# A recommendation tower on one core: second layer as three products of rounded parts, first bias as a row of the weights, a one-hot ring of three halves, and another start

## The chip, the cores and the metric

The kernel runs as one program on one core of a Trainium2 chip. The metric is the device time of one execution in microseconds (us), from inputs in HBM to the output in HBM. The kernel before took 391.31, 391.81 and 392.46 us in three timed executions. TensorE (PE) multiplies, ScalarE (ACT) and VectorE (DVE) do elementwise work, GpSimd (POOL) issues gathers, SyncE (SP) issues all other DMAs.

## What is computed

For 2048 samples, 26 embedding rows of 128 numbers are looked up and joined by one dense row. The 27 rows of a sample give 351 dot products. These and the dense row go through three layers:

```python
e = jnp.stack([tbl_0[ids[:, 0]], ..., tbl_25[ids[:, 25]]], axis=1)      # 2048 x 26 x 128
combined = jnp.concatenate([e, r_dense_x[:, None, :]], axis=1)          # 2048 x 27 x 128
interact = jnp.einsum('bfd,bgd->bfg', combined, combined)
z = interact[:, TRIU_I, TRIU_J]                                         # 2048 x 351
h = jnp.concatenate([z, r_dense_x], axis=1)                             # 2048 x 479
h = jnp.maximum(h @ W_top1 + b_top1, 0.0)                               # 512
h = jnp.maximum(h @ W_top2 + b_top2, 0.0)                               # 256
y = h @ W_top3                                                          # 2048 x 1
```

## The kernel before

The samples are cut into 16 tiles of 128; two tiles make a superblock (eight of them, s = 0 to 7, with tiles t = 0 and 1). Everything is float32 or a pair of rounded float32 parts (`f32r`, "hi" and "lo") whose products are summed.

Lookups come in three ways. Eight tables of 1000 rows are held in SBUF as `table_hi` and `table_lo` and are looked up by matmul with a one-hot matrix: DVE builds it with eight comparisons per table (`build`, L908), the first four for one half of the table's rows and the other four for the other. `onehot` is a ring of two tables (HOTS = 2). PE (`lookup_part`, L453) multiplies all eight pieces of `table_hi` and then all eight of `table_lo`. The ids that `build` compares are spread over the partitions from DRAM by SP (`spread_ids`, L333 and L336), half of a superblock's tables at a time; DVE shifts them at L900. The other 18 tables come by indirect DMA, one per tile and table, which POOL issues in order (`gather`, L403); part by part PE waits for them (`rows_fill`, L494) and transposes them. For five of the tiles table 9 comes row by row on SP instead (`load_rows`): 40 batches, each a load of 16 row numbers into registers (L359) and 16 DMAs of 512 bytes (L364).

Then for each tile PE multiplies features with themselves (`gram`, L523), ACT copies the results out, DVE transposes and packs them (`pack`, L919 and L927), PE turns them (`z_fill`, L500), ACT and DVE make `zT_hi` and `zT_lo` (L956), and a superblock later come layer 1 (L540 for the dense rows, L546 for z as three `f32r` products), ReLU with bias on ACT (`relu1`, L797), layer 2 (`layer2`, L557, plain float32), and layer 3 on DVE (`layer3`, L963 and L967). The grams of superblock s stand in PE's program between the lookups of superblock s + 1.

The order on each engine is that of the program text, written out in `superblock(s)` for PE, ACT and DVE. The last superblock has an order of its own: its two tiles go through the layers one by one (`tile_layer2`, L600; `tile_layer3`, L991 and L993; `pack_last`). SP's order matters here too: tables, ids, the rows of the first layer's weights (`w1z_raw`, which lie in the buffers `h1` and `h2` until ACT and DVE have split them: `high_w1z`, `low_w1z` at L973), the other weights (L344 to L349), and then for each s and t a dense tile (L311), three or four batches of rows, and the next superblock's ids.

At the start each table is split: ACT rounds it (`table_hi`), PE copies the rounded part to PSUM (`copy_high`, L466; not for table 0), and DVE subtracts (`split`, L1055), once for each table ahead of its `build`.

## Time and profile before

| | |
|---|---|
| timed executions | 391.31, 391.81, 392.46 us |
| profiled execution, its own time | 390.72 us |
| its span, first to last instruction | 388.6 us |
| busy, share of the span | PE 94%, weight loads 90%, DVE 54%, ACT 62%, POOL 71% |
| mean granted TensorE clock | 0.996 of full |
| DMA | 30.24 MB, mean 78 GB/s |

Busy time of PE is that of overlapping matmuls, so it does not say how near PE is to its peak. POOL's 71% counts its indirect DMAs alone and not the time between them. What SP does is not among the busy times at all; its issues are in the timeline of its queue.

### The profile page before, as it was taken

Reading aid. Unit: us, or ns where it says so; the run is one execution under the profiler, and the core shown is the slowest. Engines: PE = TensorE matmul, PEld = TensorE weight load, DVE = VectorE, ACT = ScalarE, POOL = GpSimd, SP = SyncE. Lnnn points to the kernel's source line nnn. Section 1 sums busy time; section 2 is a strip of 40 time slices with the busy share of each in tenths; the row PEclk is TensorE's granted clock in tenths of the full one; section 3 lists DMA queues with packets and bytes.
Section 4 is the critical chain, followed back from the end, with each engine's and each line's share of the span. In section 5 each row is a group of like instructions: output and inputs, shape, how many; then the busy total and the mean of one; then the engine's idle time right before and its main releaser. Section 6 shows DMA issues by size and latency. Waiting matters only on the chain. (4 is left out here: it accounts for less than half of the span.)

```text
span 388.6 us, 9370 instructions
## 1 busy us (share of the span) xinstructions
PE 364.7 (94%) x2924; PEld 348.1 (90%) x2924; DVE 211.0 (54%) x792; ACT 241.0 (62%) x713; POOL 275.8 (71%) x290
## 2 busy tenths in 40 slices
PE   3988989799999999999998999989999998999987
PEld 1978979699899999999897999979999997999885
DVE  7897566614756456453666346463564543840344
ACT  5546678545766676665765566656667666567562
POOL 5777777777777777777777777777777777777400
PEclk9999999989999999999999999999999999999999
DMA  8954612222131322213213132122314214111100
GB/s 228 264 147 110 179 55 84 57 74 71 51 89 52 89 57 63 76 51 67 79 51 91 55 83 58 57 84 55 86 55 89 57 51 94 56 48 57 41 2 1
DMA packets 23434, 30.24 MB, mean 78 GB/s; under 512 B 12722, under 2 KB 16378, under 8 KB 23385
## 3 DMA queue, kind: packets, MB, share of 16 engines
q0 software_dynamic: 9056, 18.56, 18.6%
q1 hardware_dynamic: 14329, 11.09, 10.3%
q8 instruction: 23, 0.38, 0.4%
q14 instruction: 26, 0.21, 0.2%
HBM read 29.59 MB, written 0.05 MB: 76 GB/s over the span
## 5 line engine op out<-in xcount | busy, mean ns | idle before, releaser
L403 POOL DMA_INDIRECT rows<-in_tbl,gather_ids x283 | 275.0, 972 | 88.6 <-issue 86.0
L731 ACT ACTIVATE gram_sb<-gramp 27x104 f32<-27x104 f32 x488 | 121.6, 249 | 72.5 <-PE gramp L523 67.3
L908 DVE TENSOR_SCALAR onehot<-ids_all 125x256 fp32r<-125x256 f16 x512 | 130.2, 315 | 62.9 <-PE lookp L453 58.4
L523 PE MATMUL gramp<-features 128*123 128x104 f32 x992 | 122.7, 269 | 3.3 <-ACT features L731 1.8
L523 PEld LDWEIGHTS gramp<-features 128*123 128x123 f32 x992 | 116.3, 187 | 5.4 <-issue 5.1
L453 PE MATMUL lookp<-onehot,table_hi 125*128 125x256 f32 x512 | 78.9, 295 | 2.7 <-DVE onehot L908 2.7
L453 PE MATMUL lookp<-onehot,table_lo 125*128 125x256 f32 x512 | 75.6, 291 | 0.0
L453 PEld LDWEIGHTS lookp<-onehot,table_hi 125*128 125x128 f32 x512 | 66.9, 193 | 5.8 <-DVE onehot L908 5.1
L453 PEld LDWEIGHTS lookp<-onehot,table_lo 125*128 125x128 f32 x512 | 66.0, 192 | 0.0
L919 DVE STREAM_TRANSPOSE gram_sb<-gram_sb 128x832 f32<-128x832 f32 (+2 forms) x18 | 17.1, 948 | 61.7 <-issue 44.0
L731 ACT ACTIVATE features<-fillp 128x512 f32<-128x512 f32 (+1 forms) x64 | 34.7, 547 | 8.7 <-PE fillp L494 8.2
L731 ACT ACTIVATE features<-gramp 128x512 f32<-128x512 f32 (+2 forms) x36 | 30.6, 851 | 14.7 <-PE gramp L494 10.6
L731 ACT ACTIVATE features<-lookp 128x512 f32<-128x512 f32 x32 | 26.1, 861 | 16.9 <-PE lookp L453 16.6
L494 PE MATMUL fillp<-ident,rows 128*128 128x128 f32 x176 | 30.1, 275 | 1.6 <-DMA rows<-in_tbl,gather_ids 1.2
L557 PE MATMUL mlpp<-w_sb,h 128*128 128x256 f32 x112 | 28.9, 380 | 0.0
L494 PEld LDWEIGHTS fillp<-ident,rows 128*128 128x128 f32 x176 | 21.6, 141 | 5.0 <-ACT features L731 1.5
L797 ACT ACTIVATE h<-mlpp,b_sb 128x256 f32<-128x256 f32 x28 | 11.8, 471 | 22.5 <-PE mlpp L546 22.5
L546 PE MATMUL mlpp<-zT_hi,w1z_hi 126*128 126x256 f32 x84 | 25.0, 298 | 0.0
L546 PE MATMUL mlpp<-zT_lo,w1z_hi 126*128 126x256 f32 x84 | 23.8, 283 | 0.0
L546 PE MATMUL mlpp<-zT_hi,w1z_lo 126*128 126x256 f32 x84 | 23.7, 282 | 0.0
L494 PE MATMUL gramp<-ident,rows 128*128 128x128 f32 x123 | 18.8, 274 | 5.1 <-DMA rows<-in_tbl,gather_ids 4.9
L557 PEld LDWEIGHTS mlpp<-w_sb,h 128*128 128x128 f32 x112 | 19.1, 191 | 1.4
(86 smaller groups left out, 247.8 us busy)
## 6 DMA issues: line engine op xcount, KB each, us to landing
rows_by_row<-in_tbl SPq DMA_DIRECT2D x640, 0.5 KB
rows<-in_tbl,gather_ids POOLq DMA_INDIRECT x283, 2.5
ids_all<-ids_dram SPq DMA_DIRECT2D x8, 250.0 KB
features<-in_tbl SPq DMA_DIRECT2D x4, 448.0 KB
ids_all<-ids_dram SPq DMA_DIRECT2D x12, 125.0 KB
rows<-in_r_dense_x SPq DMA_DIRECT2D x16, 64.0 KB, 4.2
rows<-in_tbl SPq DMA_DIRECT2D x2, 448.0 KB
w_sb<-in_W_top SPq DMA_DIRECT2D x1, 512.0 KB, 5.0
```

Of the source, the lines that this page charges most:

```text
L403: pool.indirect_dma_start(rows[:, t, SLOTS.index(f), :], None, tables[f], bass.IndirectOffsetOnAxis(ap=gather_ids[:, s * 2 + t, f:f + 1], ...
L453: last = pe.matmul(lookp[g % 2][:, j * SB:(j + 1) * SB], table[:, k, c, :], onehot[:, k % HOTS, c, :], start=(half == 0 and c == 0), stop= ...
L494: last = pe.transpose(fillp[bank][:, j * D:(j + 1) * D], src, ident[:, :])
L523: last = pe.matmul(bank[0:GW, q * 4 * GC:(q + 1) * 4 * GC], quad.rearrange("d j f -> d (j f)")[:, 0:GW], quad[:, :, 0:GC], start=True, sto ...
L546: last = pe.matmul(units(n), w[:, c, n * P:(n + 1) * P], zT[:, c, :], start=False, stop=(c == ZC - 1 and w is w1z_lo), skip_group_check=True)
L557: last = pe.matmul(mlpp[:, 0, t * N2:(t + 1) * N2], h1[:, c, t * P:(t + 1) * P], w2_sb[:, c, :], start=(c == 0), stop=(c == N1 // P - 1))
L731: return act.activation(o, i, ACT.Copy)
L797: last = act.activation(h1[:, n, :], mlpp[:, half, n % 2 * SB:(n % 2 + 1) * SB], ACT.Relu, bias=b1_sb[:, n:n + 1])
L908: last = dve.tensor_scalar(onehot[:, k % HOTS, c, :], ids_all[0:RP, g, j, :], float(c), None, ALU.is_equal)
L919: return dve.transpose(gramsT[:, :, :].rearrange("p g f -> p (g f)")[:, flat], grams[:, :, :].rearrange("p g q -> p (g q)")[:, flat])
```

## The change

Layer 2 becomes three `f32r` products: ACT writes `h1` rounded (one activation for a half of the units, where there were two), DVE makes `h1_lo` from PSUM by max and subtract (`low_h1`), and `w2` is split into `w2_hi` (ACT) and `w2_lo` (DVE). The first bias becomes row 126 of the first chunk of `w1z`, against a row of ones in `zT_hi` (and of zeros in `zT_lo`). `w2`, `w3` and `b2` are loaded later: in superblock 1 behind the dense tile of t = 1, once `w1z_lo` is made, since they lie where `w1z_raw` lay (`stage` and `head`). Layer 3 works in place in PSUM, and PE's `next_layer1` waits for its end. The one-hot ring holds three halves of a table instead of two tables, and PE goes through a table half by half, high part and low part of each. At the start ACT drains the ids ahead of table 0, table 0 gets a `copy_high` too, and DVE builds table 0's one-hot ahead of its split; the row of ones is made behind the clearing of `gram_sb`.

```diff
-    HOTS = 2
+    HOTS = 3
-        onehot = sb("onehot", [RP, HOTS, CH, SB], f32r)
+        onehot = sb("onehot", [RP, HOTS, CH // 2, SB], f32r)
@@ SP
             for c, at, row, n in W1Z_RUNS:
                 sp.dma_start(w1z_raw[c][at:at + n, :], w1[row:row + n, :]).then_inc(w1z_loaded, 16)
+            sp.dma_start(w1z_raw[0][ZK:ZK + 1, :], b1.unsqueeze(0)).then_inc(w1z_loaded, 16)
             spread_ids(1, 1)
             sp.dma_start(w1d[:, :], w1[PAIRS:PAIRS + D, :]).then_inc(weights_loaded, 16)
-            (the loads of w2_sb, w3_rows, b1_sb and b2_rows)
@@ SP, in the loop over s and t
                     load_dense(t, s * 2 + t)
+                    if s == 1 and t == 1:
+                        sp.wait_ge(w1z_lo_ready, ZC)
+                        sp.dma_start(w2_raw, w2.rearrange("(c p) n -> p c n", p=P)).then_inc(w2_loaded, 16)
+                        sp.dma_start(w3_rows, bass.AP(w3.tensor, w3.offset, [[0, P], [1, N2]])).then_inc(head_loaded, 16)
+                        sp.dma_start(b2_rows, bass.AP(b2.tensor, b2.offset, [[0, P], [1, N2]])).then_inc(head_loaded, 16)
@@ PE
             def lookup_part(s, k, n):
-                half, c0 = n // 2, n % 2 * (CH // 2)
+                j, half = k - AT[g], n // 2
+                m = (s * NO + k) * 2 + half
+                if n % 2 == 0:
+                    pe.wait_ge(onehot_built, m + 1)
+                table = (table_hi, table_lo)[n % 2]
+                for c in range(CH // 2):
+                    last = pe.matmul(lookp[g % 2][:, j * SB:(j + 1) * SB], table[:, k, half * CH // 2 + c, :],
+                                     onehot[:, m % HOTS, c, :], start=..., stop=...)
-                if n == 3:
+                if n % 2 == 1:
                     last.then_inc(looked_up, 1)
             def layer2(u, t, half):
+                if t == 0:
+                    pe.wait_ge(h1_lo_ready, u * 2 + half + 1)
                 for c in (2 * half, 2 * half + 1):
-                    last = pe.matmul(mlpp[:, 0, t * N2:(t + 1) * N2], h1[:, c, t * P:(t + 1) * P], w2_sb[:, c, :], ...)
+                    for h, w in ((h1, w2_hi), (h1, w2_lo), (h1_lo, w2_hi)):
+                        last = pe.matmul(mlpp[:, 0, t * N2:(t + 1) * N2], h[:, c, t * P:(t + 1) * P], w[:, c, :], ...)
             def next_layer1(u):
-                pe.wait_ge(h2_ready, u + 1)
+                pe.wait_ge(y_ready, u + 1)
@@ DVE
             def build(s, k):
-                if k >= HOTS:
-                    dve.wait_ge(looked_up, s * NO + k - HOTS + 1)
+                for half in range(2):
+                    m = (s * NO + k) * 2 + half
+                    if m >= HOTS:
+                        dve.wait_ge(looked_up, m - HOTS + 1)
+                    (four comparisons, onehot_built + 1)
+            def low_h1(u, half):
+                dve.wait_ge(h1_ready, u * 2 + half + 1)
+                at = slice(2 * half, 2 * half + 2)
+                dve.scalar_tensor_tensor(h1_lo[:, at, :], mlpp[:, half, :].rearrange("p (n k) -> p n k", n=2), 0.0,
+                                         h1[:, at, :], ALU.max, ALU.subtract).then_inc(h1_lo_ready, 1)
@@ DVE, superblock(s), s = 7
                     join_w1z()
+                    low_h1(s - 1, 0)
+                    low_h1(s - 1, 1)
                     pack(s, 0)
                     layer3(s - 1)
+                    tile_low_h1(0, 0)
                     for g in range(1, GP, 2):
                         drain_gram(g)
+                    tile_low_h1(0, 1)
                     pack_last()
                     tile_layer3(0)
+                    tile_low_h1(1, 0)
+                    tile_low_h1(1, 1)
                     tile_layer3(1)
@@ DVE, superblock(s), s < 7
                 build(s + 1, 1)
+                if mlp:
+                    low_h1(s - 1, 0)
+                    low_h1(s - 1, 1)
                 build(s + 1, 2)
+                if s == 1:
+                    low_w2()
@@ DVE, start
+            dve.tensor_scalar(zT_hi[ONES, 0, :], ..., 1.0, None, ALU.add).then_inc(ones_made, 1)
+            dve.tensor_copy(zT_lo[ONES, 0, :], ...).then_inc(ones_made, 1)
-            for k in range(NO):
-                split(k)
-                build(0, k)
+            build(0, 0)
+            split(0)
+            zero_pads(1)
+            for k in range(1, NO):
+                split(k)
+                build(0, k)
+            dve.wait_ge(ids_transposed, 1)
+            zero_pads(0)
```

On SP's queue this is the stretch from the dense first-layer weights (`w1d`) to the first row batch of superblock 1, tile 1, before; `w_sb`, `w_rows`, `b_sb` and `b_rows` are w2, w3, b1 and b2, and `bank_drained0` is PE's and ACT's use of the rows buffer.

```order
L344 DMA w1d<-in_W_top 128x512
L345 DMA w_sb<-in_W_top 128x4x256
L346 DMA w_rows<-in_W_top 128x256
L347 DMA b_sb<-in_b_top 128x4x1
L349 DMA b_rows<-in_b_top 128x256
L311 DMA rows<-in_r_dense_x 128x128 [waits bank_drained0,row_ids_ready]
...
L333 DMA ids_all<-ids_dram 125x1024 [waits onehot_built]
L311 DMA rows<-in_r_dense_x 128x128 [waits bank_drained0]
L359 TENSOR_LOAD row_ids
L364 DMA rows_by_row<-in_tbl 1x512 x16
```

The same stretch of the changed kernel, whose lines have other numbers:

```order
L362 DMA w1d<-in_W_top 128x512
L327 DMA rows<-in_r_dense_x 128x128 [waits bank_drained0,row_ids_ready]
...
L350 DMA ids_all<-ids_dram 125x1024 [waits onehot_built]
L327 DMA rows<-in_r_dense_x 128x128 [waits bank_drained0]
L390 DMA stage<-in_W_top 128x4x256 [waits w1z_lo_ready]
L391 DMA head<-in_W_top 128x256
L392 DMA head<-in_b_top 128x256
L372 TENSOR_LOAD row_ids
L377 DMA rows_by_row<-in_tbl 1x512 x16
```

The loads of w2, w3 and b2 moved from ahead of the first row batches to between the batches, and the first of them now waits for DVE's split of the first-layer weights.

On DVE, this is the start up to the first one-hot of table 0, before (`hi_ready` is ACT's rounded table, `bank_drained0` the drained ids):

```order
L1040 CAST features<-gather_ids 128x2x8 x8
L1042 MEMSET h 128x1024
L1043 MEMSET h 128x512
L1033 MEMSET features 128x128x5
L1045 CAST ident_r<-ident 128x128
L1033 MEMSET features 128x128x5 [waits ids_transposed]
L1055 TENSOR_TENSOR table_lo<-rows,table_hi 125x1024 [waits hi_ready]
L908 TENSOR_SCALAR onehot<-ids_all 125x256 [waits bank_drained0]
```

The same start in the changed kernel, up to the split of table 1:

```order
L1102 TENSOR_SCALAR zT_hi<-gram_sb 31x256 [waits grams_zeroed]
L1103 CAST zT_lo<-gram_sb 31x256
L1106 CAST features<-gather_ids 128x2x8 [waits gather_ids_loaded]
L1106 CAST features<-gather_ids 128x2x8 x8
L1108 CAST ident_r<-ident 128x128
L1109 MEMSET stage 128x1024
L1110 MEMSET head 128x512
L944 TENSOR_SCALAR onehot<-ids_all 125x256 [waits bank_drained0]
...
L1114 TENSOR_TENSOR table_lo<-rows,mlpp 125x1024 [waits hi_copied,onehot_built]
L1096 MEMSET features 128x128x5
L1114 TENSOR_TENSOR table_lo<-rows,mlpp 125x1024 [waits hi_copied]
```

Two small operations stand ahead of the cast of the ids, the first one-hot stands ahead of the first split, and the first split reads its rounded part from PSUM (`mlpp`) instead of SBUF (`table_hi`).

## Rows read from the trace of the kernel before

**Rows 1.** The page, busy us, share of the span and instructions: the row of engines.
```profile
PE 364.7 (94%) x2924; PEld 348.1 (90%) x2924; DVE 211.0 (54%) x792; ACT 241.0 (62%) x713; POOL 275.8 (71%) x290
```

**Rows 2.** Waits: engine, line, waited for: us in total, times, longest.
```profile
POOL rows L403 <- issue: 86.0, 282, 0.3
...
DVE ids_all L900 <- DMA ids_all<-ids_dram: 6.3, 2, 6.1
...
PE gramp L494 <- DMA rows<-in_tbl,gather_ids: 4.9, 3, 2.1
```

**Rows 3.** SP's queue: timeline (start us, us, engine line op), and L359 by source.
```profile
40.35 1.15 SPq L345 DMA_DIRECT2D w_sb<-in_W_top  x1
...
64.03 0.37 SPq L311 DMA_DIRECT2D rows<-in_r_dense_x  x1
65.75 18.57 SPq L364 DMA_DIRECT2D rows_by_row<-in_tbl  x48
...
153.34 2.09 SPq L311 DMA_DIRECT2D rows<-in_r_dense_x  x1
...
322.23 0.95 SPq L336 DMA_DIRECT2D ids_all<-ids_dram  x2
...
L359 SPq TENSOR_LOAD <-row_ids x40: 1147/1233/1302, 43.6 to 315.8; - x40
```

**Rows 4.** Timeline of DVE and PE, superblock 6, tile 1.
```profile
327.79 0.49 DVE L900 TENSOR_SCALAR ids_all<-ids_all,minus_row 125x1024 f16<-125x1024 f16 x1 [6.06 <-DMA ids_all<-ids_dram]
...
329.40 0.74 PE L453 MATMUL lookp<-onehot,table_hi 125*128 125x256 f32 x4 [0.98 <-DVE onehot L908]
...
331.11 1.00 PE L523 MATMUL gramp<-features 128*123 128x104 f32 x8
```

**Rows 5.** Timeline of DVE and PE, superblock 0, tile 1.
```profile
60.41 2.02 DVE L908 TENSOR_SCALAR onehot<-ids_all 125x256 fp32r<-125x256 f16 x8 [2.07 <-PE lookp L453]
62.47 1.90 DVE L973 TENSOR_TENSOR w1z_lo<-h,w1z_hi 126x512 fp32r<-126x512 f32 x3
...
60.92 1.19 PE L453 MATMUL lookp<-onehot,table_hi 125*128 125x256 f32 x8
```

**Rows 6.** Timeline of DVE and PE, the start.
```profile
3.46 0.79 DVE L1040 CAST features<-gather_ids 128x16 f16<-128x16 int32 x9
...
14.58 1.22 DVE L1055 TENSOR_TENSOR table_lo<-features,mlpp 125x1024 fp32r<-125x1024 f32 x1 [1.08 <-PE mlpp L466]
...
31.98 2.12 DVE L908 TENSOR_SCALAR onehot<-ids_all 125x256 fp32r<-125x256 f16 x8
...
34.73 1.12 PE L453 MATMUL lookp<-onehot,table_lo 125*128 125x256 f32 x8
```

**Rows 7.** Timeline of PE, a layer 2 piece and a run of lookups.
```profile
321.11 1.03 PE L557 MATMUL mlpp<-w_sb,h 128*128 128x256 f32 x4
321.98 0.60 PE L494 MATMUL fillp<-ident,rows 128*128 128x128 f32 x4
...
342.00 1.13 PE L453 MATMUL lookp<-onehot,table_lo 125*128 125x256 f32 x8
342.96 0.60 PE L494 MATMUL fillp<-ident,rows 128*128 128x128 f32 x4
```

**Rows 8.** Timeline of POOL and PE (third and last gather, last fill); L403 by source.
```profile
6.87 2.29 POOL L403 DMA_INDIRECT rows<-in_tbl,gather_ids  x1 [0.31 <-issue]
...
364.32 0.94 POOL L403 DMA_INDIRECT rows<-in_tbl,gather_ids  x1 [0.30 <-issue]
...
368.69 0.27 PE L494 MATMUL fillp<-ident,rows 128*128 128x128 f32 x1
...
DMA to landing us min/median/max: 2.4/2.5/3.2
```

**Rows 9.** Timeline of DVE and PE, the last tile.
```profile
378.74 0.38 DVE L919 STREAM_TRANSPOSE gram_sb<-gram_sb 128x192 f32<-128x192 f32 x1
...
379.67 0.27 PE L582 MATMUL gramp<-ident,scratch 128*126 128x128 f32 x1
```

More of the change, by code:

```diff
@@ L164, in dlrm_tower @@
         grams, gramsT = gram_sb[:, 0], gram_sb[:, 1]
[L165 to L170 removed]
+        zT_hi = sb("zT_hi", [ZK + 1, ZC, SB], f32r)
+        zT_lo = sb("zT_lo", [ZK + 1, ZC, SB], f32r)
+        h1 = sb("h1", [P, N1 // P, SB], f32r)
+        h1_lo = sb("h1_lo", [P, N1 // P, SB], f32r)
+        w2_hi = sb("w2_hi", [P, N1 // P, N2], f32r)
+        w2_lo = sb("w2_lo", [P, N1 // P, N2], f32r)
+        stage = sb("stage", [P, N1 // P, N2], fp32)
+        head = sb("head", [P, 2, N2], fp32)
+        w3_rows, b2_rows = head[:, 0], head[:, 1]
+        w1z_stage = [stage[:, 0:2, :], stage[:, 2:4, :], head[:, :, :]]
+        w1z_raw = [w1z_stage[c][z_rows(c)].rearrange("p a b -> p (a b)") for c in range(ZC)]
+        w2_raw = stage[:, :, :]
         y = sb("y", [P, TILES], fp32)
@@ L471, in first_lookup @@
             def first_lookup(k):
-                if k + 1 < NO:
+                if 0 < k < NO - 1:
                     copy_high(k + 1)
                 for n in range(4):
+                    if k == 0 and n == 1:
+                        copy_high(1)
                     lookup_part(0, k, n)
@@ L599, in tile_layer2 @@
                 for c in (2 * half, 2 * half + 1):
-                    last = pe.matmul(tile_h2p[t], h1[:, c, t * P:(t + 1) * P], w2_sb[:, c, :],
-                                     start=(c == 0), stop=(c == N1 // P - 1))
+                    for w in (w2_hi, w2_lo):
+                        pe.matmul(tile_h2p[t], h1[:, c, t * P:(t + 1) * P], w[:, c, :],
+                                  start=(c == 0 and w is w2_hi), stop=False)
+                pe.wait_ge(tile_h1_lo_ready, t * 2 + half + 1)
+                for c in (2 * half, 2 * half + 1):
+                    last = pe.matmul(tile_h2p[t], h1_lo[:, c, t * P:(t + 1) * P], w2_hi[:, c, :],
+                                     start=False, stop=(c == N1 // P - 1))
                 if half == 1:
@@ L707, in _ @@
             pe.wait_ge(ident_made, 1)
-            for g in range(NL):
+            for g in range(NL - 1):
                 ids_fill(0, 0, g)
+            copy_high(0)
+            ids_fill(0, 0, NL - 1)
             for k in range(NO - 2):
@@ L813, in drain_grams @@
                         high_w1z(g)
+                    if s == 1 and t == 0 and g < 2:
+                        high_w2(g)
             def superblock(s, phase):
@@ L878, in _ @@
             act.wait_ge(lo_ready, NO)
+            act.wait_ge(ones_made, 2)
             superblock(0, 0)
```

186 lines of the change are left out of this document (93 added, 93 removed).

## The prediction, made before the changed kernel ran

> **What bounds the kernel now.** I read the page's row of engines first. PE is busy for 94% of the span and everything else for far less [rows 1], so at first sight an edit on PE counts in full. The table of waits corrects that. POOL waits for nothing but its own issue, 282 times of at most 0.3 us: its gathers run back to back, the last of them from 364.32, whatever PE does [rows 2, 8]. PE waits 4.9 us for gathered rows [rows 2], so where it is ahead it meets them. The third view is the timeline of SP's queue, which no busy share shows. From 64.03 on it goes without a gap through dense tiles, ids, 40 loads of row numbers and 640 small DMAs (48 of them in 18.57 us), up to the last spread of ids at 322.23 [rows 3]. That spread is the fourth thing to see: DVE waited 6.06 us for it, until 327.79, and PE then waited for the one-hot until 329.40 [rows 4]. So there are three nearly equal chains (PE, POOL's gathers, SP's queue), and in superblock 6 the queue is the late one. From 331.11 on PE is nearly always busy to the end. I therefore ask what the change does to the time at which PE passes 331.11, and what it does behind that.
>
> **Layer 2.** A piece of layer 2 is two products of 128x256 by float32. It takes 321.98 - 321.11 = 0.87 us [rows 7]. It becomes six `f32r` products. Eight lookups of the same width take 342.96 - 342.00 = 0.96 us, 0.12 each [rows 7], so six take 0.72 and a piece gains 0.15 us. A superblock has four pieces: 0.6 us, and over the seven superblocks with a layer 2 of their own, 4.2 us. Bounds: 0.4 us if a weight load or a change of type between the products costs 0.03 more each, up to 0.8 us if the products keep nearer to what the columns alone need. Taken alone this would be a gain of a full per cent. But six of the seven lie before 329.40, where PE waits for the ids. What they gain, it waits longer. Only superblock 7's counts: -0.6 us.
>
> **SP's queue.** The loads of w2, w3, b1 and b2 leave the place at 40.35 [rows 3], which gives SP about 2 us there. It then comes to the dense tile of superblock 1, tile 1 at 62 instead of 64.03, and there it has to wait for `w1z_lo_ready`. Before, that was at 62.47 + 1.90 = 64.37 [rows 5]. It now comes later by two steps.
>
> First, the ring. In front of `low_w1z` DVE builds table 6. Before, it could start when table 4 had been looked up, at 60.41 [rows 5]. With three halves in the ring, the second half of table 6 has to wait until the first half of table 5 has been looked up. PE now does these eight matmuls where the high ones of table 5 stood, 60.92 to 62.11 [rows 5]. The second half is then built from 62.2 to 63.25 (half of a build of 2.02), and `low_w1z` ends at 65.15: 0.8 us later.
>
> Second, the start. The two operations for the row of ones stand ahead of the casts of the ids, which began at 3.46 [rows 6], and I take 0.75 us for them with the wait for the cleared `gram_sb` (nearest row: a comparison of 256 columns is 2.02 / 8 = 0.25 us [rows 5]; bounds 0.4 and 1.0). The ids go through PE, ACT and PE to DVE, so table 0's one-hot is done 0.75 later than the ids allow and its split waits for a `copy_high` more. Against this, DVE no longer waits 1.08 us at 14.58 [rows 6], and two clearings leave the loop's front. Following DVE through eight rounds of a split (1.22, overlapping by 0.08) and a build (2.07), I get the last build's end at 35.1 instead of 31.98 + 2.12 = 34.10 [rows 6], 1.0 us later. PE then has eight matmuls left (0.96) where it had four and eight (1.44): 0.5 us back. PE enters superblock 0 0.5 us later (bounds -0.5 and +1.2). This is passed on to `w1z_lo_ready`: 65.15 + 0.5 = 65.65.
>
> Then come the three loads. An issue without a full ring costs 0.37 us, as the dense tile's at 64.03; behind other loads w2's took 1.15 [rows 3]. Three cost 1.2 us by the first, 2.3 by the second with its neighbours in proportion, and 3 if the ring fills behind w2's 512 rows as it does behind a spread, where a dense tile's issue took 2.09 [rows 3]. The queue has just stood still for 3 us, so I take 1.5, near the cheap end. The next row-number load starts at 65.65 + 1.5 + 0.05 = 67.2. Before, it started behind the dense tile, at 64.03 + 0.37 + 0.05 = 64.45. **The queue is 2.75 us late** (bounds: 1.2 and 5).
>
> From there to 322.23 it has 37 batches and no wait that could take any of it back: three batches take 18.57 us and one register load of 1.23 more, 6.6 us a batch [rows 3]. So the last spread lands at 327.79 + 2.75 = 330.55.
>
> **What PE sees.** DVE shifts the ids (0.49) and builds half a table (1.03): PE starts at 332.15, where it started at 329.40 [rows 4]. Before, its eight high matmuls lasted to 331.11, 1.71 us, since the second four waited for the second half. Now eight matmuls belong to one half and take 1.03. PE passes what was 331.11 at 333.2, which is +2.1 us = 2.75 - 0.68.
>
> The other spreads are late by the same 2.75, but their DVE waits before were at most 6.3 - 6.1 = 0.2 us in all [rows 2], and from the first layer 2 piece of a tile 1 to its first lookup PE has eight microseconds of its own work, 321.11 to 329.40 [rows 4, 7]. I cost them at nothing; if one of them does break through, it eats the lead that PE loses anyway at 332.
>
> **The rest.** `low_h1` (two a superblock, about 0.65 us each) stands between DVE's builds 1 and 2. PE uses up a half in 1.8 us and DVE makes one in 1.03, so the ring refills: nothing. ACT's one activation for two is off the path: nothing. In the last superblock `next_layer1` waits for the end of layer 3 and not for its first operation: 0.1 us. In the last tile `tile_low_h1(0, 1)` stands between DVE's last drain and `pack_last`, which started at 378.74 [rows 9]. It costs 0.4 us, and PE's turn at 379.67 [rows 9] waits for it. Four pieces of layer 2 give back 0.15 each; two of them end in a hop from ACT over DVE to PE. Sum of the tail: -0.1 us (bounds -0.6 and +0.5).
>
> **Sum**: +2.75 - 0.68 - 0.6 + 0.1 - 0.1 = +1.5 us. The profiled execution took 390.72 us by its own time (span 388.6), so it would take 392.2. The median of the timed ones is 391.81, 1.1 us above that execution, and the same difference on it gives **393.3 us**. What can be told from no change is 0.3%, 1.2 us, so the forecast lies just outside. By the bounds of the queue (1.2 to 5) and of the tail, this case's own range is 391.3 to 395.5.
>
> **Rival 1: the gathers decide, and it is faster.** If SP's queue is not late (`w1z_lo` made before SP comes, or loads that cost nothing), PE's time at 331.11 keeps the same spread but loses 0.68 us by the halves, and 0.6 by layer 2 behind it: -1.3 us, 390.5. If the queue were even early by the 2 us of the moved loads, the gathers are next. The last one starts at 364.32 and lands 2.5 us later, at 366.8, and PE used it at 368.69 [rows 8]: 1.9 us to win, about 389.9. For it: the loads do leave the front. Against: SP's wait stands where `w1z_lo` was made at 64.37 already [rows 5], behind SP's arrival.
>
> Here the third gather bears on it. It took 2.29 us where others take 0.94 [rows 8], and beside it DVE ran the split of table 0. The Trainium skill, page "SBUF — State Buffer", section "SBUF: two separate sides", says that VectorE and GpSimd share one pair of ports, which an operation with two SBUF inputs locks against a GpSimd operation that reads SBUF. The length of the third gather agrees with that. By the rule table 0's split now blocks nothing, since its rounded part comes from PSUM. Without that rule the chain of gathers stays where it is. As a mechanism of this kernel: 2.29 - 0.94 = 1.35 us earlier for every later gather, 3.2 us to win instead of 1.9 and 388.6 us at the best. In my forecast the gathers are not what PE waits for at the end, so the sum is the same by either. Chance of rival 1 in all its forms 0.14, of which the earlier gathers have 0.04.
>
> **Rival 2: slower by more.** SP's ring fills behind w2. The dense issue of 2.09 us behind a spread is what it looks like [rows 3]. It decides from about 4 us of lateness on: then a second spread breaks through too, and it costs 4.5 to 5 - 1.3 = +3.5 us, 395.3. For it: w2 has 512 rows of 1 KB, a spread of two DMAs 1000 rows. Against: the ring is empty when w2 is issued. Chance 0.14.
>
> **Rival 3: the lateness is lost on the way.** The queue lags at 67, but less, by 1.2 to 1.6 us (a start that is no later, loads at 0.37 each). The end is then within 0.3 us of before: 391.8. This is the lower part of the main case. Chance 0.20; the main case without it 0.52.
>
> **How the numbers follow.** Slower by over 0.3% (over 393.0): most of the main case (0.36 of 0.52) and rival 2: 0.50. Within 0.3%: the rest of the main case, rival 3, and 0.02 of rival 1: 0.38. Faster: 0.12. The range that holds it 8 times in 10 leaves out the gathers' best and a full ring with more behind it: 390.4 to 395.6.
>
> **What would show it.** Right: SP's first register load behind the loads of w2, w3 and b2 near 67, the last spread issued near 325; PE's wait for the one-hot in superblock 6, tile 1 grown from 0.98 us [rows 4] to about 4 us in one piece; more PE waits for gathers than 4.9 us; six products of layer 2 in 0.7 us. Wrong: a last spread at 322 or earlier, or a PE that is not waiting at 330. The third gather's length shows the port rule. If `pack_last` does not start 0.4 us later against its drain, the tail term is wrong.

## The result, and the profile after

The changed kernel took 394.14 us (median of nine executions, 392.73 to 395.85), the kernel before, on the same chip, 391.26 us. The ratio is 1.0078, with a 95% interval of 1.0044 to 1.0111: slower, by 1.7 to 4.3 us. The forecast was 393.3 us and slower: +1.5 us, where the medians differ by 2.9 and the two profiled spans by 2.0.

The profiled execution took 392.73 us (span 390.6), 2.0 us more than that of before. It is the fastest of the nine: the others have the same or a lower mean clock (0.986 or 0.987 in five of nine, 0.991 in the rest, the profiled one among them; the profiled execution of before had 0.996). The analysis explains the 2.0 us between the two profiled spans. What the median has on top (0.9 us) is no more than the interval leaves open; the lower clock of five of the nine points to one more slow stretch of the kind described below, but those executions have no trace.

The row of engines says little, as before did [rows 1]: PE's busy time fell by 2 us and the kernel is slower.

```profile
PE 362.5 (93%) x2990; PEld 350.2 (90%) x2990; DVE 221.2 (57%) x814; ACT 237.3 (61%) x697; POOL 275.0 (70%) x290
```

The table of waits does speak (engine, line, waited for: us, times, longest). It answers [rows 2]: DVE waits for spread ids 14.4 us where it was 6.3, in five places, and for gathers PE waits 4.9 + 2.7 where it was 4.9 + 1.2 (the row that stands alone below is that of before).

```profile
POOL rows L421 <- issue: 86.0, 282, 0.3
...
DVE ids_all L936 <- DMA ids_all<-ids_dram: 14.4, 5, 7.5
...
PE gramp L513 <- DMA rows<-in_tbl,gather_ids: 4.9, 3, 3.3
PE lookp L468 <- DVE onehot L944: 2.9, 1, 2.9
...
PE fillp L513 <- DMA rows<-in_tbl,gather_ids: 2.7, 4, 1.0
```
```profile
PE fillp L494 <- DMA rows<-in_tbl,gather_ids: 1.2, 3, 0.7
```

SP's queue (timeline: start us, us, engine line op) answers [rows 3].

```profile
62.77 0.37 SPq L327 DMA_DIRECT2D rows<-in_r_dense_x  x1
66.01 0.40 SPq L390 DMA_DIRECT2D stage<-in_W_top  x1
66.45 0.50 SPq L391 DMA_DIRECT2D head<-in_W_top  x1
66.99 0.43 SPq L392 DMA_DIRECT2D head<-in_b_top  x1
68.77 18.64 SPq L377 DMA_DIRECT2D rows_by_row<-in_tbl  x48
...
156.43 1.76 SPq L327 DMA_DIRECT2D rows<-in_r_dense_x  x1
...
324.30 0.95 SPq L353 DMA_DIRECT2D ids_all<-ids_dram  x2
```

SP comes to the dense tile 1.3 us earlier than before, stands still for 2.86 us until `w1z_lo` is made, issues the three loads in 1.5 us, and its first row batch begins 3.0 us late (68.77 for 65.75). The last spread is only 2.07 us late (322.23 before); why is taken up behind the experiments.

Then DVE and PE in superblock 6, tile 1, against [rows 4]:

```profile
329.47 0.53 DVE L936 TENSOR_SCALAR ids_all<-ids_all,minus_row 125x1024 f16<-125x1024 f16 x1 [7.54 <-DMA ids_all<-ids_dram]
...
331.05 0.74 PE L468 MATMUL lookp<-onehot,table_hi 125*128 125x256 f32 x4 [2.87 <-DVE onehot L944]
331.62 0.64 PE L468 MATMUL lookp<-onehot,table_lo 125*128 125x256 f32 x4
332.10 1.75 PE L542 MATMUL gramp<-features 128*123 128x104 f32 x8
333.55 1.20 PE L468 MATMUL lookp<-onehot,table_hi 125*128 125x256 f32 x4
334.55 1.05 PE L468 MATMUL lookp<-onehot,table_lo 125*128 125x256 f32 x4
335.40 1.10 PE L542 MATMUL gramp<-features 128*123 128x104 f32 x8
```

PE starts 1.65 us late and comes to the gram, which was at 331.11, 0.99 us late. The gram there is the surprise: eight gram products took 1.00 us before and take 1.75 here, four lookups 1.20 for 0.72. The view by stretches (us, then busy time of PE, weight loads, DVE, ACT, POOL, the granted clock, DMA share, GB/s) shows why, before and after:

```profile
331.00:336.00 5.00, 5.00 (x47) 5.00 (x46) 4.86 (x20) 2.21 (x9) 3.78 (x5) 1.00 0.15 44
```
```profile
331.00:336.00 5.00, 4.95 (x29) 4.96 (x30) 4.84 (x17) 0.99 (x4) 3.78 (x5) 0.66 0.20 56
```

The granted clock is full in the first and 0.66 on average in the second: from 332.2 to 335.6 it stood at 1.2 GHz instead of 2.4. Ahead of it PE had waited 2.87 us. Two periods of lookups and a gram (331.05 to 336.27) took 5.22 us.

Superblock 7 and the tail, against [rows 8, 9]:

```profile
363.70 0.60 PE L513 MATMUL fillp<-ident,rows 128*128 128x128 f32 x4
...
368.63 0.71 PE L586 MATMUL mlpp<-scratch,w1d 128*128 128x128 f32 x4 [0.36 <-DVE mlpp L1013]
...
370.95 0.27 PE L513 MATMUL fillp<-ident,rows 128*128 128x128 f32 x1
...
382.11 0.33 PE L604 MATMUL gramp<-ident,scratch 128*126 128x128 f32 x1 [0.17 <-DVE scratch L959]
```

The sum along PE, after minus before, in the profiled executions:

| place | after | before | lag |
|---|---|---|---|
| last spread issued (SP) | 324.30 | 322.23 | +2.07 |
| DVE's shift of its ids | 329.47 | 327.79 | +1.68 |
| first lookup of the last half | 331.05 | 329.40 | +1.65 |
| gram behind it (halves: -0.66) | 332.10 | 331.11 | +0.99 |
| superblock 7, first fill (slow clock) | 345.52 | 342.96 | +2.56 |
| first gram of its layer 2 stretch | 353.94 | 351.27 | +2.67 |
| fill behind its layer 2 (-0.57) | 363.70 | 361.60 | +2.10 |
| last fill | 370.95 | 368.69 | +2.26 |
| start of the last two pieces of layer 2 | 386.00 | 383.73 | +2.27 |
| DVE's layer 3 behind them | 387.79 | 385.85 | +1.94 |
| end of the span | | | +2.0 |

### The profile page after: what moved, and what is told of

It reads as the page before. It is cut to its first block and busy times, and to the rows that moved or that the text cites. A ratio compares the mean times of both kernels' runs of the same rounds, so it can differ in the third digit from the quotient of the medians.

```text
span 390.6 us, 9582 instructions
## 1 busy us (share of the span) xinstructions
PE 362.5 (93%) x2990; PEld 350.2 (90%) x2990; DVE 221.2 (57%) x814; ACT 237.3 (61%) x697; POOL 275.0 (70%) x290
## 5 line engine op out<-in xcount | busy, mean ns | idle before, releaser
L468 PE MATMUL lookp<-onehot,table_hi 125*128 125x256 f32 x512 | 92.0, 302 | 3.2 <-DVE onehot L944 2.9
L468 PE MATMUL lookp<-onehot,table_lo 125*128 125x256 f32 x512 | 82.7, 284 | 0.0
L468 PEld LDWEIGHTS lookp<-onehot,table_hi 125*128 125x128 f32 x512 | 70.5, 193 | 5.5 <-DVE onehot L944 5.1
L468 PEld LDWEIGHTS lookp<-onehot,table_lo 125*128 125x128 f32 x512 | 71.3, 192 | 0.2
L565 PE MATMUL mlpp<-zT_hi,w1z_hi 126*128 126x256 f32 (+1 forms) x84 | 25.6, 304 | 0.0
L565 PE MATMUL mlpp<-zT_lo,w1z_hi 126*128 126x256 f32 (+1 forms) x84 | 24.2, 288 | 0.0
L565 PE MATMUL mlpp<-zT_hi,w1z_lo 126*128 126x256 f32 (+1 forms) x84 | 24.0, 286 | 0.0
L824 ACT ACTIVATE h<-mlpp 128x512 fp32r<-128x512 f32 x14 | 8.4, 598 | 25.6 <-PE mlpp L565 25.6
L513 PEld LDWEIGHTS gramp<-ident,rows 128*128 128x128 f32 x123 | 14.1, 141 | 6.2 <-issue 5.8
L579 PE MATMUL mlpp<-w_hi,h 128*128 128x256 f32 x56 | 18.1, 322 | 0.0
```

The lines of the kernel that those rows point to most:

```text
L468: last = pe.matmul(lookp[g % 2][:, j * SB:(j + 1) * SB], table[:, k, half * CH // 2 + c, :], onehot[:, m % HOTS, c, :], start=(n == 0 and ...
L513: last = pe.transpose(fillp[bank][:, j * D:(j + 1) * D], src, ident[:, :])
L565: last = pe.matmul(units(n), w[z_rows(c), c, n * P:(n + 1) * P], zT[z_rows(c), c, :], start=False, stop=(c == ZC - 1 and w is w1z_lo), ski ...
L579: last = pe.matmul(mlpp[:, 0, t * N2:(t + 1) * N2], h[:, c, t * P:(t + 1) * P], w[:, c, :], start=(c == 0 and w is w2_hi and h is h1), sto ...
L824: act.activation(h1[:, 2 * half:2 * half + 2, :], mlpp[:, half, :].rearrange("p (n k) -> p n k", n=2), ACT.Relu).then_inc(h1_ready, 1)
```

## The experiments

All were timed in five rounds beside the kernel before; each ratio is to it. "The last spread" is that of tile 1 of superblock 7's ids, issued at 322.23 before.

### 1 and 2: the last spread ahead of the batches of its tile, in either kernel

```diff
                     load_dense(t, s * 2 + t)
+                    if (s, t) == (SUPER - 2, 1):
+                        spread_ids(s + 1, t)
                     for batch in itertools.islice(batches, BATCHES[2 * (s - 1) + t]):
                         load_rows(batch)
-                    if s < SUPER - 1:
+                    if s < SUPER - 1 and (s, t) != (SUPER - 2, 1):
                         spread_ids(s + 1, t)
```

In the changed kernel:

> The changed kernel with one edit on SP's queue: the last spread of ids (superblock 7, second half of the tables) is issued ahead of the four row batches of superblock 6, tile 1, and no longer behind them. Theory 1 (SP's queue is late and PE stands at the last spread): in the changed kernel PE waited 2.87 us there, and its clock fell for 1.5 us more of work. Both go, about 4.4 us less than the changed kernel and 1.5 us less than before, PE's wait for the one-hot in superblock 6 under 0.3 us, granted clock there 1.00. The last gather (issued at 363.6, used at 370.95) has 4.8 us to spare, so it does not take this back. Theory 2 (the new start, the ring of three halves or DVE's added work make it slower): the last spread is not what is waited for in sum, under 1 us of change against the changed kernel. Theory 3 (PE's extra matmuls cost more than they give): no change.

In the kernel before:

> The kernel before with the same edit on SP's queue. Theory 1: the kernel before had the same stall, 0.98 and 0.39 us and half a table of work between, so it gains 1.0 to 1.5 us (ratio 0.996 to 0.9975); the last gather was used 1.9 us after it landed, so the gain still fits. Theories 2 and 3: no change, since they place the cost in what the change added.

Measured: the changed kernel with it takes 386.70 us, ratio 0.9875 (0.984 to 0.991); the kernel before with it 389.94, ratio 0.9953 (0.9927 to 0.9979), a little more than was expected. So the place of one transfer decides whether the changed kernel is slower, and it cost the kernel before something too. In the first of the two (SP, POOL and PE of its timeline):

```profile
299.39 1.53 SPq L353 DMA_DIRECT2D ids_all<-ids_dram  x2
...
362.85 0.95 POOL L423 DMA_INDIRECT rows<-in_tbl,gather_ids  x1 [0.30 <-issue]
...
326.89 0.71 PE L470 MATMUL lookp<-onehot,table_hi 125*128 125x256 f32 x4
...
365.40 0.30 PE L515 MATMUL fillp<-ident,rows 128*128 128x128 f32 x1
```

PE begins the lookups of the last half at 326.89 instead of 331.05, 4.16 us earlier, and its clock is 1.00 throughout, which gives the 1.5 us back: 5.66, and the span is 5.7 shorter. Some 1.1 us of it is not the edit's: PE comes to the gram ahead of these lookups at 325.18 instead of 326.24, in an execution without the earlier slow stretch of the changed kernel's (see below). By the ratios the gain is larger still (0.9875 for 1.0078, some 8 us, where about 4.4 was expected). Five of these six executions have a mean clock of 1.00, those of the changed kernel 0.986 to 0.991; that fits, but the traces show it for one execution of each only.

PE now uses the last gathered rows 2.55 us after their gather was issued. The quickest landing in the view of the gathers of before was 2.4 [rows 8], so next to nothing is left there. PE does not wait at that place, though: its last wait for gathered rows is one of 1.50 us, until 299.62. From there on it has its own work, and meets the last gather as it lands.

### 3: the three loads alone moved into superblock 1, in the kernel before

```diff
@@ SP, start
-            (the loads of w2_sb, w3_rows and b2_rows)
@@ SP, in the loop
+                    if s == 1 and t == 1:
+                        sp.wait_ge(w1z_lo_ready, ZC)
+                        (the loads of w2_sb, w3_rows and b2_rows)
```

PE waits for these loads ahead of its first layer 2.

> The kernel before with the queue part of the change alone: w2, w3 and b2 are loaded behind the dense tile of superblock 1, tile 1, once w1z_lo is made; all else as before (b1 stays a load at the front, plain float32 layer 2, ring of two tables). Theory 1: SP waits until 64.4 and issues three loads until 65.8, so it is 1.4 us late (the changed kernel: 3.0 at that place), the last spread comes 0.8 to 1.4 us later, PE's wait for the one-hot grows from 0.98 to about 2 us. Slower by 0.8 to 1.4 us, and by up to 1.5 us more if the clock falls after that wait. Theory 2 or 3: no change, as none of their parts is in it.

Measured: 393.07 us, ratio 1.0029 (0.9997 to 1.0062). The first register load begins at 66.24 (64.45 before), the last spread is at 324.23 (322.23), and PE waits 2.75 us for the one-hot in one piece. The clock falls too, in a kernel that has nothing else of the change:

```profile
324.23 0.95 SPq L337 DMA_DIRECT2D ids_all<-ids_dram  x2
...
331.08 2.15 PE L456 MATMUL lookp<-onehot,table_hi 125*128 125x256 f32 x8 [2.75 <-DVE onehot L913]
```
```profile
331.00:336.00 5.00, 4.92 (x27) 4.62 (x28) 4.83 (x20) 0.99 (x4) 3.80 (x4) 0.66 0.20 52
```

So this part alone makes the delay and the slow clock, in the one execution that was profiled. In time it shows only as a tendency; by the traces its span is 2.8 us longer.

### 4 and 5: the wait filled with matmuls nobody needs

```diff
+                if n == 0 and s == SUPER - 1 and k == NO // 2:
+                    for _ in range(22):        # 38 in the second run
+                        pe.matmul(lookp[g % 2][:, 0:SB], table_hi[:, k, 0, :], ..., start=True, stop=True)
                 if n % 2 == 0:
                     pe.wait_ge(onehot_built, m + 1)
```

PE's wait for the drained bank now stands ahead of the fill, since the fill writes into it.

> The changed kernel with 22 more matmuls of 128x256 on PE ahead of the wait for the first one-hot of superblock 7's table 4, into a bank that the first lookup overwrites. They fill some 2.7 us of PE's wait of 2.87 us. Theory 1 with the clock as a term of its own: the granted clock stays at 1.00 behind the wait instead of 0.66 over 331 to 336, and the kernel takes 1.5 us less than the changed kernel (about +1.4 us against before). If the clock were not the cause of the slow grams and lookups behind the wait (DVE or SBUF traffic at that time instead), they stay slow and the time stays that of the changed kernel.

With 22 the fill ended early: PE did 2.87 us of it and then still waited 4.18, and the clock was 0.67 in the stretch from 331 to 336. The ratio is 1.0062 (1.0033 to 1.0091). That says nothing on the clock, so it was done again with 38.

> As with 22 matmuls ahead of the wait, but 38 (about 5 us): with 22 PE had come 3 us earlier than in the changed kernel's profile and still waited 4.2 us behind them, so the clock fell all the same and the run told nothing. If idle time is what lowers the clock, PE's wait behind the 38 is under 2.5 us, the granted clock over 331 to 336 is 1.00, eight lookups and eight grams behind the wait take 1.8 us and not 3.3, and the kernel takes up to 1.5 us less than the changed kernel (ratio about 1.004); the 38 may themselves overshoot by up to 2 us where the spread comes early. If it is what DVE and SBUF do at that time, the lookups behind the wait stay slow.

Timeline of PE, and the stretch:

```profile
326.51 4.80 PE L464 MATMUL lookp<-table_hi 125*128 125x256 f32 x38
331.82 0.75 PE L472 MATMUL lookp<-onehot,table_hi 125*128 125x256 f32 x4 [0.51 <-DVE onehot L948]
332.40 0.63 PE L472 MATMUL lookp<-onehot,table_lo 125*128 125x256 f32 x4
332.87 1.00 PE L546 MATMUL gramp<-features 128*123 128x104 f32 x8
333.65 0.72 PE L472 MATMUL lookp<-onehot,table_hi 125*128 125x256 f32 x4
```
```profile
331.00:336.00 5.00, 4.49 (x39) 4.29 (x38) 4.83 (x19) 1.26 (x6) 3.78 (x5) 1.00 0.21 52
```

The ids are as late as before the fill, the wait is as long, but PE works through it: the clock stays full (in the four traces in which PE idles 1.75 to 4.18 us there, it falls) and a period takes 1.83 us (333.65 - 331.82). Two make 3.66 where the changed kernel took 5.22: the slow clock cost 1.56 us there. The ratio is 1.0013 (0.9959 to 1.0067). It tends the right way, but against 1.0078, measured beside other runs of before, that is not told apart; the rows are what shows it.

### 6: the three loads issued by ScalarE

```diff
-                    if s == 1 and t == 1:                      # SP
-                        sp.wait_ge(w1z_lo_ready, ZC)
-                        (three loads)
             act.wait_ge(w1z_lo_ready, ZC)                      # ACT, as it was
+            (the same three loads, issued by act)
```

> The changed kernel, in which ACT and not SP issues the loads of w2, w3 and b2, where ACT enters superblock 1; SP's queue has neither the wait for w1z_lo nor the three issues, and the last spread stays behind its batches. Theory 1: the register load behind the dense tile of superblock 1, tile 1 starts near 63.2 instead of 67.5, so the last spread is issued near 320.5 instead of 324.3 (before: 322.2), PE's stall at the last spread is under 1 us and the clock does not fall behind it. The gathers then bound PE: 3.5 to 6 us less than the changed kernel, 1 to 3 us less than before. If the queue's lateness did not come from this wait, the last spread stays near 324 and the time that of the changed kernel.

Measured: 389.32 us, ratio 0.9917 (0.9866 to 0.9968). SP's first register load behind the dense tile is at 63.76, 0.7 us earlier than before the change (64.45), the last spread at 321.24, the first lookup of the last half at 328.09, and the clock is full around 332. PE waits for the last gather:

```profile
364.73 0.94 POOL L416 DMA_INDIRECT rows<-in_tbl,gather_ids  x1 [0.30 <-issue]
...
367.35 0.30 PE L508 MATMUL fillp<-ident,rows 128*128 128x128 f32 x1 [0.48 <-DMA rows<-in_tbl,gather_ids]
```

Everything else of the change is in this kernel. What made the change slower is SP's part of it: the wait and the three issues on its queue.

### 7: the wait behind the first batch

```diff
-                    if s == 1 and t == 1:
-                        (wait and three loads)
-                    for batch in itertools.islice(...):
+                    for i, batch in enumerate(itertools.islice(...)):
                         load_rows(batch)
+                        if s == 1 and t == 1 and i == 0:
+                            (wait and three loads)
```

> The changed kernel with the wait for the low half of the first layer's weights, and the three loads behind it (W2, W3, b2), put behind the first of the row batches of superblock 1, tile 1, instead of ahead of it. In the changed kernel's trace SP waited 2.86 us at that place with nothing to do, and its first register load of that tile began at 67.47, against 64.45 in the kernel before. A batch takes SP about 3 us, so the wait should find its condition met. Theory (what makes the queue late is the wait, more than the three issues): the last spread lands 1.0 to 2.0 us earlier than in the changed kernel, its DVE shift begins near 328, and the time is 0.5 to 3 us below the changed kernel's (ratio to the kernel before 0.999 to 1.006); if PE's idle time ahead of the last half's first lookup falls under 2.1 us, the clock stays up there too, and the larger gain holds. Rival (the lateness is made by the loads themselves and by what is issued later): the first register load is earlier, but the last spread is not, and the ratio stays 1.007 to 1.009.

```profile
64.51 0.26 SPq L350 DMA_DIRECT2D ids_all<-ids_dram  x1
64.83 0.37 SPq L327 DMA_DIRECT2D rows<-in_r_dense_x  x1
66.53 5.12 SPq L377 DMA_DIRECT2D rows_by_row<-in_tbl  x16
71.70 0.41 SPq L392 DMA_DIRECT2D stage<-in_W_top  x1
72.16 0.50 SPq L393 DMA_DIRECT2D head<-in_W_top  x1
72.70 0.43 SPq L394 DMA_DIRECT2D head<-in_b_top  x1
74.47 12.16 SPq L377 DMA_DIRECT2D rows_by_row<-in_tbl  x32
```

The wait is gone: the first load follows the batch by 0.05 us. The loads still cost 1.5 us: the lag against before is 0.8 at the dense tile (64.83 for 64.03) and 2.3 at the next tile's spread (86.69 for 84.37). But in this profiled execution SP came to the place 2.06 us later than in the changed kernel (64.83 for 62.77): its very first spread, which waits for the ids' way through PE, ACT and DRAM, was issued at 25.23, where others had it between 22.1 and 23.9. The trace can't say what the edit does to the last spread (324.46). The time is 393.15 us, ratio 1.0013 (0.998 to 1.0046): by the ratios 0.65 of the 0.78% would be the wait's, by the medians (393.15 beside 391.64) only 0.39, and the intervals overlap. Inconclusive on the size. One expectation failed: PE waited only 1.75 us for the one-hot, and its clock was halved from 332.8 all the same.

```profile
331.44 0.73 PE L468 MATMUL lookp<-onehot,table_hi 125*128 125x256 f32 x4 [1.75 <-DVE onehot L944]
```

### 8: what layer 2 is worth where nothing hides it

The kernel of experiment 1, with layer 2 as plain float32 again, in the last superblock's `tile_layer2` too (`h1` and `w2` unsplit for PE; DVE and ACT still make the low parts):

```diff
-                    for h, w in ((h1, w2_hi), (h1, w2_lo), (h1_lo, w2_hi)):
-                        last = pe.matmul(mlpp[:, 0, t * N2:(t + 1) * N2], h[:, c, t * P:(t + 1) * P], w[:, c, :], ...)
+                    last = pe.matmul(mlpp[:, 0, t * N2:(t + 1) * N2], h1[:, c, t * P:(t + 1) * P], w2_raw[:, c, :], ...)
```

> The changed kernel with the last spread ahead of its batches, and layer 2 as two plain float32 products again (h1 in float32, times the raw w2; low_h1 and the split of w2 still run, unused). It prices the layer-2 part where the queue is out of the way. PE spends 0.6 us more in each of seven superblocks, 4.2 us in all. If that mattered in full, the kernel takes 390.9 us against 386.7. By theory 1 six of the seven are hidden behind the wait for the gathers, which ends PE's lead at each tile 0 (the last fill there came at 365.40, 2.55 us behind the last gather's issue), so it takes 0.6 to 1.5 us more than 386.7.

Measured: ratio 0.9903 (0.9856 to 0.9949) against 0.9875, so some 1.1 us by the ratios, with wide intervals; the spans differ by 1.7 us. Not 4.2 us. PE waits 4.8 us for gathered rows here (3.0 + 1.8) and 5.7 in experiment 1's kernel (3.7 + 2.0): 0.9 us of its gain in earlier superblocks turns into waits.

### 9 and 10: the third gather

In the kernel of experiment 1, table 0's split reads its rounded part from SBUF again:

```diff
-                dve.tensor_tensor(table_lo[:, k], table_raw[k], hi_copy..., ALU.subtract)
+                high = table_hi[:, 0] if k == 0 else hi_copy.rearrange(...)
+                dve.tensor_tensor(table_lo[:, k], table_raw[k], high, ALU.subtract)
```

> The changed kernel with the last spread ahead of its batches, and DVE's split of table 0 reads the rounded part from SBUF (table_hi) again instead of PSUM; order and waits as in the changed kernel. Before, the gather beside that split took 2.59 us to the next, in the changed kernel none did (1.25). If an operation with two SBUF inputs holds up the gather's issue, one gather near 10.4 us takes up to 1.3 us more, the last gather is issued at 364.1 instead of 362.85, and since the gathers bound this kernel it takes about 1.3 us more (388.0 against 386.7). If the long gather had another cause (the tables' loads at 7 us, the clearing of features), all gathers stay at 1.25 and the time stays 386.7.

And the other way round, the kernel before as in experiment 2, with table 0's rounded part copied to PSUM and read from there. Of the edit only DVE's part is shown; PE's copy of table 0 stands ahead of its last `ids_fill` of the start:

```diff
-                if k == 0:
-                    dve.wait_ge(hi_ready, 1)
-                    high = table_hi[:, 0]
-                else:
-                    dve.wait_ge(hi_copied, k)
-                    high = hi_copy.rearrange("p h (c d) -> p (h c) d", d=D)
+                dve.wait_ge(hi_copied, k + 1)
+                high = hi_copy.rearrange("p h (c d) -> p (h c) d", d=D)
```

> The kernel before with its last spread ahead of the row batches of its tile, as in the run of the kernel before with that edit alone (ratio 0.9953), and besides with table 0's high half copied by ScalarE and its split read from the copy, not from PSUM's store in SBUF as before; that is the one part of the change that touches the port beside which the third gather took 2.62 us. Theory (with the spread early, the gathers set the end, and the third one's slow issue is carried to it): the third gather takes 0.9 to 1.3 us, the last gather is issued 0.8 to 1.4 us earlier than 365.19, and the ratio falls to 0.990 to 0.993. Rival (the lead is lost on the way, or the end hangs on PE's work): third gather short, last gather unchanged within 0.3 us or the ratio unchanged at 0.995.

The gathers beside the split, in POOL's and DVE's timeline: first the changed order with the split back on SBUF (experiment 9),

```profile
10.68 1.73 POOL L423 DMA_INDIRECT rows<-in_tbl,gather_ids  x1 [0.30 <-issue]
...
10.36 1.23 DVE L1117 TENSOR_TENSOR table_lo<-rows,table_hi 125x1024 fp32r<-125x1024 f32 x1 [0.60 <-PE mlpp L485]
```

then the kernel before with the early spread, without the copy (experiment 2) and with it (experiment 10):

```profile
6.83 2.32 POOL L405 DMA_INDIRECT rows<-in_tbl,gather_ids  x1 [0.30 <-issue]
```
```profile
6.97 0.94 POOL L405 DMA_INDIRECT rows<-in_tbl,gather_ids  x1 [0.30 <-issue]
```

The long gather goes where the split with two SBUF operands goes, and disappears with it. It took 1.73 to 2.32 us for 0.94 (the third gather of the changed kernel took 0.94), and it ended 0.82 us behind the split (12.41 for 11.59 here, 9.15 for 8.33 in experiment 2). That is what the Trainium skill's page "SBUF — State Buffer", section "SBUF: two separate sides", lets one expect of a VectorE operation with two SBUF inputs beside a GpSimd operation that reads SBUF; the runs agree. The changed kernel is not free of it: `low_w2` has two SBUF inputs too, and in experiment 11 a gather beside it took 1.89 us (1.16 in the changed kernel), again to 0.82 us behind the operation's end:

```profile
89.80 1.89 POOL L418 DMA_INDIRECT rows<-in_tbl,gather_ids  x1 [0.30 <-issue]
...
89.65 1.23 DVE L1026 TENSOR_TENSOR w_lo<-stage,w_hi 128x1024 fp32r<-128x1024 f32 x1
```

Whether that is worth time at the end is not shown. Experiment 10 has ratio 0.9923 (0.9894 to 0.9952) for 0.9953 in experiment 2, its last gather is at 363.94 for 365.19 (-1.25) and PE's last fill at 367.22 for 368.31 (-1.09), as expected. But the intervals overlap, PE waits for the last gather in neither, and the last gather's time differs as much between executions for other reasons: it was at 362.77 in experiment 3, whose third gather took 2.19 us, and at 364.73 in experiment 6, whose third took 0.94. In experiment 9 the gather was 0.8 us longer, the last one only 0.3 later, and the time (ratio 0.9877) can't be told from experiment 1's, where 1.3 us more was expected.

### 11: both repairs together

The early spread, ScalarE's loads, and `tile_low_h1(0, 1)` moved behind the first piece of `pack_last`.

> The changed kernel with its last spread ahead of the row batches of its tile, the three loads (W2, W3, b2) issued by ScalarE at superblock 1 instead of by SP, and the low part of the last tile's first layer computed behind the first piece of the last pack instead of ahead of it. If the gathers set the end, as the trace with the earlier spread alone says (last gather 362.85, last fill 365.40, slack 0.05 us), then the loads bring nothing more, and the moved low part at most 0.4 us: ratio to the kernel before 0.984 to 0.988. Rival (SP's queue still counts): the last gather is earlier by 1 us or more and the ratio falls below 0.984.

Measured: 387.97 us, ratio 0.9892 (0.985 to 0.9935), just outside the expected range and not better than experiment 1's 0.9875. With the spread early SP's lateness no longer shows in the time. That the gathers set the end is not shown here: the last one came 1.1 us later than in experiment 1 (363.99 for 362.85), and PE used it 2.99 us after its issue without a wait. The best kernel of the study is the changed one with its last spread ahead of its batches, 386.70 us: faster than before by 0.9 to 1.6%.

## Why the prediction was right, and where not

The mechanism and the sign held: SP's queue is made late in superblock 1, nothing up to superblock 6 carries to the end, there it costs PE a wait, and six of seven gains of layer 2 are hidden. The size came out near by luck: one term of the sum is missing (the slow clock, +1.57 us), and two parts of the delay were smaller in the profiled execution (0.68 and 0.39 us), by amounts that other profiled executions vary by as well.

- **Queue late by 2.75 us: measured 3.02** (first register load at 67.47). Its parts: `w1z_lo` was made at 65.98, not 65.65 (the ring and the start together +1.6 instead of 1.3); the loads took 1.46, as taken (1.5).
- **The last spread 2.75 us late: measured 2.07, by luck of the execution.** The lag falls in three steps, at the dense tiles that are issued behind a double spread: such an issue took 2.09, 2.02 and 1.88 us before, and 1.76, 1.70 and 1.56 after, 0.97 less in all. The prediction took one of these rows [rows 3] as a fixed price. It is not, and it does not go by SP's lateness: it was 2.04, 1.81 and 1.92 us in experiment 6, where SP is earlier than before, and 2.05, 1.96 and 2.50 in experiment 8, where SP is later than in the changed kernel. The double spread that stands at 293.09 before was issued at 293.02 to 294.04 in the three profiled kernels with SP's queue as before up to there, and at 295.38 to 296.61 in the six with the wait and the loads where the change has them; the middle values differ by 2.9. So the forecast lateness fits the set better than the one execution, and rival 3 (a lateness lost on the way) has nothing in these rows that would repeat.
- **PE sees +2.1 at the gram: measured +0.99.** The spread was issued 0.68 less late, and DVE had it 5.17 us after its issue instead of 5.56, 0.39 less (5.06 in experiment 3, 5.31 in experiment 7: this too varies). The term of the halves, -0.68, was measured as -0.66.
- **The slow clock: missing.** The wait was forecast at about 4 us and came as 2.87 for 0.98; either way it was priced as its length. What PE did after it ran at half clock for 3.4 us, +1.57 us along PE (the lag grows from 0.99 to 2.56), 1.56 by the periods against experiment 5. This term and the two before it cancel to within 0.5 us: 2.1 predicted for 2.56 measured behind that stretch.
- **Layer 2 in superblock 7, -0.6: measured -0.57.** A piece takes 0.80 us (355.58 to 356.38), not 0.72, against 0.87 [rows 7]; over the whole stretch with its four pieces the gain is 0.14 each.
- **`next_layer1`, +0.1: measured about +0.2**; PE waits 0.36 us for `mlpp`, where there was no wait.
- **Tail, -0.1: measured -0.26.** `pack_last` started 0.28 us later against its drain, not 0.4, and the turn behind it waits 0.17; the first two pieces of layer 2 give that back (lag 2.27 at both ends). The last two give 0.33 (2.27 to 1.94), near the forecast 0.15 each.
- **"The other spreads cost nothing": not true of the trace, and true of the end only by the argument below.** DVE's waits for ids are five, not two. The gather issued at 206.56, beside a 250 KB spread at 206.71, released PE only at 211.48; PE idled 3.27 us and its clock was halved for the first time, from 212.7 on. The lead that this takes is lost at 329 anyway, as the prediction said of a break-through; that the spread delays the gather fits the times but was not isolated.
- **Rival 1** (faster, if the queue is not late) did not come, but experiments 1 and 6 are its conditions, and its mechanism held: with SP out of the way PE runs up to the gathers, 389.3 us with ScalarE's loads (predicted 389.9), and 386.7 with the early spread. The "best" with the shorter third gather was 388.6, 3.2 us below before. By the spans experiment 1 is 3.7 below, and by the timed executions more, as their clock is higher too. That the third gather made the last one earlier is not shown (experiments 9 and 10).
- **Rival 2** did not come: the issues behind `w2` took 0.50 and 0.43 us, where a full ring had been expected to show as one of 2.09.
- **Two readings of rows were short.** PE's waits for gathered rows before were 4.9 + 1.2 us, not 4.9, so the growth is from 6.1 to 7.6. And of the 40 loads of row numbers 37 stand behind 64.03, as the later sum has it, not all 40. Neither enters the forecast.

## What to carry to other kernels

Follow the one queue whose last item a late stage waits for, and price anything that is put into its middle by what it delays at the end: three small loads behind a wait cost more here than the matmul time that the change saved was worth at the end (0.57 us). If a transfer is needed late and its buffer is free early, issue it ahead of long runs of small DMAs, not behind them: that alone turned +0.8% into -1.25%. Price a wait of PE at its length and, as a chance, at what the clock may do after it. And before you explain why two traces differ at a place, look at the same place in other kernels' traces: the 0.97 us that the queue seemed to catch up were an accident of two executions.

## What the runs showed of the hardware that was not expected

- PE's granted clock fell to half for 3.4 us (6.8 in experiment 9) soon after single waits of 2.75 us (experiment 3), 2.87 and 3.27 (the changed kernel) and 4.18 (experiment 4), but also after 2.08 in the kernel before (fall at 76.6), 1.75 in experiment 7 and 1.47 in experiment 6 (fall at 211.4). It did not fall after waits of 2.80 us in experiment 3 (until 210.58, the row below) and 2.63 in experiment 5 (until 210.95). So the length of one wait does not decide it. At the last spread a fall cost some 1.5 us, half a wait again.

```profile
210.58 0.63 PE L497 MATMUL gramp<-ident,rows 128*128 128x128 f32 x4 [2.80 <-DMA rows<-in_tbl,gather_ids]
```

- In the five traces in which a gather beside table 0's split on SBUF or beside `low_w2` took 1.7 us or more, it ended 0.81 or 0.82 us behind that operation's end.
- The issue behind a spread of two DMAs took 1.56 to 2.50 us over the profiled kernels, where a dense tile's takes 0.37, without an order by how late SP was.
- The time at which the ids have made their way through DRAM varies by execution: the first spread was issued at 22.12 in the kernel before, between 22.6 and 23.9 in eleven others, and at 25.23 in one.
- Six `f32r` products of 256 columns with six weights take 0.80 us, not six times the 0.12 of a run of lookups: the second starts 0.20 us behind the first (355.58 to 355.78), the others 0.11 to 0.12 apart.
